# A projected history in place of copied tails, a rebuilt block attention, and another order in norm and FFN

## The diff under test

The normalised input gets 16 columns of history in front of each chunk (one VectorE copy a chunk), and the x projection computes 16 + T columns, so that history is projected again; the history tile and its two DMAs a channel tile are gone. In the attention, scores of the first 128 tokens are computed ahead of the V projection, the exponentials are transposed unweighted, and the product with V is multiplied by the reciprocal sums in PSUM; exponentials have two buffers, and the steps of successive groups interleave. The scaled norm offset is computed on ScalarE from a negated mean. In the FFN, the low-rank product of the second matrix comes after the first tile of W2, and its eviction is waited for just before it is used. All leads, margins and windows of `plan_order` are new (the leads of stream S, the windows and RELOAD are shown), so the order of steps on every engine differs. "..." stands for lines left out, of context too.

```diff
-            "S": (-132.263, -142.72, -125.884, -124.738, -115.12, -121.48),
...
+            "S": (-106.32, -118.167, -104.139, -96.043, -89.517, -109.433),
...
-            "S": (34.764, 50.485, 30.923, 35.837, 52.115, 47.655),
...
+            "S": (46.523, 60.381, 30.273, 46.585, 62.928, 52.201),
...
-            "S": (-103.329, -108.319, -120.169, -122.997, -90.919, -109.45),
...
+            "S": (-151.471, -156.558, -183.76, -163.777, -144.276, -163.868),
...
-    WINDOW = {"SP": 0.0, "POOL": 4.604, "DVE": 22.532, "ACT": 2.061, "PE": 0.0}
-    RELOAD = 2.917
+    WINDOW = {"SP": 0.0, "POOL": 4.032, "DVE": 39.532, "ACT": 4.438, "PE": 0.099}
+    RELOAD = 24.642
...
-    fxn = sb("fxn", [128, 8, TM], BF16)
+    fxb = sb("fxn", [128, 8, 16 + TM], BF16)
...
-    hist = sb("hist", [128, 16, 16], BF16)
...
+    fxn = fxb[:, :, 16:16 + TM]
...
-            def tails_in(c):
-                sl = c % 2
-                if c >= 2 or k > 1:
-                    sy.wait_ge(*sv("x4%d" % sl, *((k, c - 2) if c >= 2 else (k - 1, c + 14))))
-                if k > 1:
-                    sy.wait_ge(*sv("th%d" % sl, k - 1, c))
-                else:
-                    sy.wait_ge(*sv("azero", 4))
-                sy.dma_start(out=xh[:, sl, 0:16], in_=hist[:, c, :]).then_inc(*at("tf%d" % sl, k, c, by=16))
...
             def x4_first(c):
...
             def x4_load(c):
...
-                tails_in(c)
-                yield k, 0.4
...
-                sy.wait_ge(*sv("tf%d" % sl, k, c))
...
-                if k < NCH - 1:
-                    sy.dma_start(out=hist[:, c, :], in_=xh[:, sl, T:T + 16]).then_inc(*at("th%d" % sl, k, c, by=16))
-                yield k, 2.7
+                yield k, 2.3
...
             def xs_store(c):
...
+                    if k < NCH - 1:
+                        sy.wait_ge(*sv("fxh", k))
...
+            if k < NCH - 1:
+                ve.wait_ge(*sv("fm", k, "x", 15))
+                ve.tensor_copy(out=fxb[:, :, 0:16], in_=fxb[:, :, T:T + 16]).then_inc(*at("fxh", k))
+                yield k, 0.2
...
+                b0, b1 = pbank[(k, "q", 6)], pbank[(k, "q", 7)]
+                take((k, "sc", 0), 2, ("pc", k, 0), b0)
...
-                        take((k, "v", h, j), 1, ("ve", k, h, j))
-                for j in range(nt):
-                    take((k, "sc", j), 2, ("pc", k, j))
-                    take((k, "pv", j), 2, ("ra", k, "t", 0, j))
+                        take((k, "v", h, j), 1, ("ve", k, h, j), b1 + (h * nt + j) % 2)
+                take((k, "sc", 1), 2, ("pc", k, 1), b1)
+                take((k, "pv", 0), 2, ("ra", k, "t", 0, 0), b0)
+                take((k, "pv", 1), 2, ("ra", k, "t", 0, 1), b1)
+                if nt == 3:
+                    take((k, "sc", 2), 2, ("pc", k, 2), b0)
+                    take((k, "pv", 2), 2, ("ra", k, "t", 0, 2), b0)
...
-                take((k, "w" + st), 1, ("vs", k, st))
...
+    def p16(T, j):
...
+        return 24 * T + 2048 * (j % 2)
...
     def vector_P(ve):
...
+                ve.tensor_scalar(out=psn[:, 1, 0:nt], in0=pmv[:, 0:nt, 0:1].rearrange("p j o -> p (j o)"), scalar1=-1.0, scalar2=None,
+                                 op0=ALU.mult)
...
-                yield k, 0.5
-                ve.wait_ge(*sv("pr", k, st))
-                ve.scalar_tensor_tensor(out=psn[:, 1, 0:nt], in0=pmv[:, 0:nt, 0:1].rearrange("p j o -> p (j o)"), scalar=-1.0,
-                                        in1=psn[:, 0, 0:nt], op0=ALU.mult, op1=ALU.mult).then_inc(*at("prs", k, st))
-                yield k, 0.15
+                yield k, 0.6
...
             def adds_and_stats(st):
...
-                for j in range(nt):
+                def scores(j):
...
-                    p16 = hT[:, 24 * T:24 * T + 1024].rearrange("p (a t) -> p a t", a=16)
...
+                def sums(j):
...
-                    ve.reduce_sum(out=nmx[:, 1, :], in_=p16, axis=AX.X).then_inc(*at("sm", k, j))
-                    yield k, 1.15
+                    ve.reduce_sum(out=nmx[:, 1, :], in_=hT[:, p16(T, j):p16(T, j) + 1024].rearrange("p (a t) -> p a t", a=16),
+                                  axis=AX.X).then_inc(*at("sm", k, j))
...
+                    yield k, 1.3
...
+                def weighted(j):
+                    b = pb(k, "pv", j)
+                    o = PB[:, b:b + 2, :].rearrange("p b t -> p (b t)")
+                    ve.wait_ge(*sv("av", k, j))
...
-                    ve.tensor_mul(out=p16, in0=nmx[:, 2, :].rearrange("p (a o) -> p a o", o=1).to_broadcast((128, 16, 64)),
-                                  in1=p16).then_inc(*at("pnm", k, j))
+                    ve.tensor_mul(out=o.rearrange("p (c e t) -> p c e t", c=8, e=2), in0=o.rearrange("p (c e t) -> p c e t", c=8, e=2),
+                                  in1=nmx[:, 2, :].rearrange("p (e c o) -> p c e o", e=2, o=1).to_broadcast((128, 8, 2, 64))).then_inc(*at("pnm", k, j))
+                    yield k, 1.2
+                    ve.wait_ge(*sv("pnm", k, j))
+                    ve.tensor_add(out=XR[:, j, :], in0=XR[:, j, :], in1=o).then_inc(*at("ra", k, "t", 0, j))
+                    yield k, 1.2
...
+                yield from scores(0)
+                yield from sums(0)
+                yield from scores(1)
+                yield from weighted(0)
+                yield from sums(1)
+                if nt == 3:
+                    yield from scores(2)
+                    bn("t", 0, 0)
+                    bn("t", 1, 0)
...
-                    ve.wait_ge(*sv("av", k, j))
-                    b = pb(k, "pv", j)
-                    ve.tensor_add(out=XR[:, j, :], in0=XR[:, j, :], in1=PB[:, b:b + 2, :].rearrange("p b t -> p (b t)")).then_inc(*at("ra", k, "t", 0, j))
-                    yield k, 1.2
-                    if j >= 1:
-                        bn("t", 0, j - 1)
-                        bn("t", 1, j - 1)
-                        yield k, 1.3
+                    yield from weighted(1)
+                    yield from sums(2)
+                    bn("t", 0, 1)
+                    bn("t", 1, 1)
+                    yield k, 1.3
+                    yield from weighted(2)
+                else:
+                    bn("t", 0, 0)
+                    bn("t", 1, 0)
+                    yield k, 1.3
...
-                for n in ("x4%d", "th%d") if k < NCH - 1 else ("x4%d",):
-                    if c >= 2:
-                        ac.wait_ge(*sv(n % (c % 2), k, c - 2))
-                if k > 1 and c < 2:
+                if c >= 2:
+                    ac.wait_ge(*sv("x4%d" % (c % 2), k, c - 2))
+                elif k > 1:
...
-                    ac.wait_ge(*sv("th%d" % c, k - 1, c + 14))
-                ac.activation(out=xh[:, c % 2, 16:16 + T], in_=FB[:, fb_u(k, "x", c), 0:T], func=AF.Identity,
+                ac.activation(out=xh[:, c % 2, 0:16 + T], in_=FB[:, fb_u(k, "x", c), 0:16 + T], func=AF.Identity,
...
             def z_evict(c):
...
-                yield k, 0.7, "exp"
+                ac.wait_ge(*sv("pr", k, st_src[st]))
+                for j in range(nt):
+                    a = ac.activation(out=psn[:, 1, j:j + 1], in_=psn[:, 1, j:j + 1], func=AF.Identity, scale=psn[:, 0, j:j + 1])
+                a.then_inc(*at("prs", k, st_src[st]))
+                yield k, 0.8 + 0.2 * nt, "exp"
...
+            def exp_scores(j):
+                b = pb(k, "sc", j)
+                ac.wait_ge(*sv("sub", k, j))
+                if j >= 2:
+                    ac.wait_ge(*sv("tt", k, j - 2))
+                    ac.wait_ge(*sv("sm", k, j - 2))
+                ac.activation(out=hT[:, p16(T, j):p16(T, j) + 1024], in_=PB[:, b:b + 2, :].rearrange("p b t -> p (b t)"), func=AF.Exp,
+                              scale=0.125).then_inc(*at("ex", k, j))
+                yield k, 1.1, "exp"
...
+            def turned(j):
+                ac.wait_ge(*sv("tt", k, j))
+                if j >= 1:
+                    ac.wait_ge(*sv("av", k, j - 1))
+                ac.activation(out=hT[:, 24 * T + 1024:24 * T + 2048], in_=PB[:, pb(k, "sc", j), :].bitcast(BF16),
+                              func=AF.Copy).then_inc(*at("pc", k, j))
+                yield k, 1.1, None
...
-            for j in range(nt):
-                b = pb(k, "sc", j)
-                ac.wait_ge(*sv("sub", k, j))
-                if j >= 1:
-                    ac.wait_ge(*sv("tt", k, j - 1))
-                ac.activation(out=hT[:, 24 * T:24 * T + 1024], in_=PB[:, b:b + 2, :].rearrange("p b t -> p (b t)"), func=AF.Exp,
-                              scale=0.125).then_inc(*at("ex", k, j))
-                yield k, 1.1, "exp"
-                ac.wait_ge(*sv("tt", k, j))
-                if j >= 1:
-                    ac.wait_ge(*sv("av", k, j - 1))
-                ac.activation(out=hT[:, 24 * T + 1024:24 * T + 2048], in_=PB[:, b, :].bitcast(BF16), func=AF.Copy).then_inc(*at("pc", k, j))
-                yield k, 1.1, None
+                    if (h, j) == (1, 0):
+                        yield from exp_scores(0)
```

(153 more changed lines are left out.)

## The program it belongs to

```python
# Mamba: D 1024, ED 2048, 16 states, conv over 15 tokens
xz = xn @ W_in.T + b_in;  xin, z = xz[..., :ED], xz[..., ED:]
xc = silu(causal_depthwise_conv(xin, 15 taps) + conv_b)
dt_low, Bm, Cm = split(xc @ W_x.T, [64, 80])
delta = softplus(dt_low @ W_dt.T + b_dt)
h = h * exp(delta * A) + delta * B * xc      # scan over tokens, per channel and state
y = (sum(h * C) + xc * D_param) * silu(z);   x = x + layernorm(x) + y @ W_out.T + b_out
# attention: 16 heads of 64, each block of 64 tokens by itself
attn = softmax(q @ k.T / 8);  x = x + attn @ v
# FFN, twice: m1, m2 are products of 4 x 4 token rows, so of rank 4
h = gelu(x @ W1.T + scale * x @ m1.T + b1);  x = x + h @ W2.T + scale * h @ m2.T + b2
```

## Where the time went without the edit

| | before |
|---|---|
| median of the runs | 3060.19 us (3045.65 to 3184.95) |
| the profiled execution | 3061.31 us, span of its slowest core 3059.8 us |
| spans of the 8 cores | 3019.0 to 3059.8 us |
| mean granted clock of PE | 0.81 on every core |
| busy: PE, VectorE (DVE), ScalarE (ACT), GpSimd (POOL) | 66%, 70%, 56%, 15% of the span |
| DMA queues, share of 16 engines | 41.0% software (POOL), 28.6% hardware (SP) |
| chain that ended last, by engine | PE 36%, DMA 20%, ACT 14%, issue 11%, DVE 9%, SP's queue 9% |
| in that chain, history loads (xh<-hist) | 3% |

### Its profile

How to read it: one execution, slowest core, us unless ns; L and a number is a source line. 1 busy time by engine, 2 the same in 40 slices (tenths; PEclk the granted TensorE clock), 3 DMA queues, 4 the chain that set the end, 5 groups by cost and what they waited for, 6 DMA issues and landing times.

```text
span 3059.8 us, 53699 instructions; the slowest of 8 cores (3019.0 to 3059.8 us)
## 1 busy us (share of the span) xinstructions
PE 2025.8 (66%) x18464; PEld 1398.7 (46%) x18464; DVE 2152.4 (70%) x1811; ACT 1722.9 (56%) x2942; POOL 463.0 (15%) x870
## 2 busy tenths in 40 slices
PE   4326535445444868967969858879838689667858
PEld 3212213223223644644745635656624556446747
DVE  3468767468777878889976988787999778940120
ACT  2446744556445758667758658568647467630222
POOL 1121101112110211110112101211101111001211
PEclk8556767667675989988989979989958889778979
DMA  7786749689893988865877857877726757525646
GB/s 147 170 219 172 191 122 218 139 219 239 198 255 87 272 237 229 236 195 155 254 238 238 229 151 210 252 225 233 208 69 182 224 156 210 158 84 187 210 149 200
DMA packets 330396, 593.98 MB, mean 194 GB/s; under 512 B 57082, under 2 KB 200890, under 8 KB 330130
## 3 DMA queue, kind: packets, MB, share of 16 engines
q0 software_dynamic: 104096, 361.42, 41.0%
q1 hardware_dynamic: 226036, 229.13, 28.6%
HBM read 420.18 MB, written 70.42 MB: 160 GB/s over the span
## 4 chain that ended last, share of the span: by engine, by line
PE 36%; DMA 20%; ACT 14%; issue 11%; DVE 9%; SPq 9%; POOL 0%; DVEq 0%; ACTq 0%; POOLq 0%
PE PB L1586 16%; PE PB L1634 8%; ACT dA L1277 6%; DMA xh<-hist 3%; DMA XS<-d_xs 3%; DVE U L927 3%; PE PB L1671 3%; DMA d_win<-fw 2%; PE FB L1455 2%; SPq L475 2%; SPq L541 2%; DMA hT<-d_yg 2%; ACT L1277 2%; DVE U L943 2%; SPq L458 1%
## 5 line engine op out<-in xcount | busy, mean ns | idle before, releaser
L927 DVE TENSOR_TENSOR_SCAN U<-dA,U 128x3088 bf16<-128x3088 f32 (+1 forms) x192 | 1128.1, 5876 | 170.2 <-ACT dA L1277 170.0
L1277 ACT ACTIVATE dA<-DXR,cst_sb 128x384 f32<-128x384 f32 (+1 forms) x1536 | 742.3, 567 | 193.0 <-DVE U L927 111.1
L1586 PE MATMUL PB<-wp_sb,hT 128*128 128x256 bf16 x5120 | 608.4, 278 | 48.4 <-DMA hT<-d_yg 34.2
L1634 PE MATMUL PB<-xnP,wp_sb 128*128 128x384 bf16 (+1 forms) x3072 | 541.2, 325 | 70.7 <-ACT hT L1367 69.2
L1586 PEld LDWEIGHTS PB<-wp_sb,hT 128*128 128x128 bf16 x5120 | 509.6, 100 | 127.2 <-issue 57.4
L1634 PEld LDWEIGHTS PB<-xnP,wp_sb 128*128 128x128 bf16 x3072 | 311.5, 103 | 248.7 <-issue 112.5
L739 POOL DMA_DIRECT2D wp_sb<-d_wp x392 | 207.2, 529 | 1425.7 <-PE PB L1634 857.1
L911 DVE TENSOR_TENSOR U<-DXR,bcB_sb 128x3072 bf16<-128x3072 bf16 (+1 forms) x192 | 301.8, 1576 | 105.3 <-DMA DXR<-DX 93.9
L943 DVE TENSOR_TENSOR U<-U,bcC_sb 128x3072 bf16<-128x3072 bf16 (+1 forms) x192 | 302.4, 1575 | 0.1
L1455 PE MATMUL FB<-fxn,fw 128*128 128x384 bf16 (+1 forms) x1280 | 256.9, 353 | 58.0 <-ACT xs L1231 38.2
L1082 DVE TENSOR_TENSOR XR<-XR,PB 128x512 f32<-128x512 f32 x96 | 64.7, 681 | 320.6 <-PE PB L1591 320.6
(11 more groups left out here) (153 smaller groups left out, 2191.4 us busy)
## 6 DMA issues: line engine op xcount, KB each, us to landing
wp_sb<-d_wp POOLq DMA_DIRECT2D x392, 512.0 KB, 5.3
DXR<-DX SPq DMA_DIRECT2D x256, 288.0 KB, 5.9
fw<-d_win POOLq DMA_DIRECT2D x160, 256.0 KB, 5.1
wp_sb<-d_qv POOLq DMA_DIRECT2D x60, 512.0 KB, 6.0
x<-xh SPq DMA_DIRECT2D x256, 99.0 KB, 4.3
DXR<-DX SPq DMA_DIRECT2D x128, 192.0 KB, 4.3
wp_sb<-wp POOLq DMA_DIRECT2D x40, 512.0 KB, 14.0
d_wp<-wp_sb POOLq DMA_DIRECT2D x40, 512.0 KB, 12.4
```

What stands on the lines that cost most here:

```text
L927: ve.tensor_tensor_scan(out=u, data0=dA[:, p % 2, 0:8 * (T + 2)], data1=u, initial=0.0, op0=ALU.mult, op1=ALU.add).then_inc(*at("scan", p))
L1277: a = ac.activation(out=seg(dA, p % 2, T)[:, 4 * h + j, 2:T + 2], in_=DXR[:, p % 3, h, 0:T], func=AF.Exp, scale=Aq[:, col:col + 1])
L1586: m = te.matmul(out=PB[:, b, q2 * 256:(q2 + 1) * 256], lhsT=lhs(pc * 8 + kk, j), rhs=w[:, kk * 256:(kk + 1) * 256], start=(pc == 0 and kk ...
L1634: m = te.matmul(out=PB[:, b + i, 0:T], lhsT=w[:, i * 1024 + c * 128:i * 1024 + (c + 1) * 128], rhs=xnP[:, c, 0:T], start=(c == 0), stop=False)
```

## A guess before measuring

No engine is full while all streams run; the back-to-back post stream counts wherever scans leave room, and ends alone on PE. Gains 12 + 25 + 15 + 30 = 82 us give 2978 us, 8 times in 10 between 2905 and 3050.

## Timing with the edit

The kernel now needs 3.5% less time.

| | before | after |
|---|---|---|
| median of four executions | 3052.92 us (of the first three, 3060.19) | 2950.64 us |
| the profiled execution, its slowest core | 3059.8 us | 2946.1 us |
| spans of the 8 cores | 3019.0 to 3059.8 us | 2899.7 to 2946.1 us |
| mean granted clock of PE | 0.81 | 0.82 |

The ratio of after to before is 0.9652, with a 95% interval of 0.9554 to 0.9749: 3.5% faster, some 106 us.

A forecast was written before the change was run, and what follows sets the result against it.

The forecast's parts named there:

- Attention in the last chunk, 12 us forecast: Last chunk's attention: first block's maximum, subtraction and exponential go under the V projection, next block overlaps; 12 us off.
- Attention in the earlier chunks, 25 us: Earlier blocks' attention: about half of PE's 95.7 us wait for weighted probabilities goes, 45 us; scans let 25 through.
- FFN order and norm offsets, 5 us at the end and 10 before: FFNs and norms: low-rank product behind first W2 tiles, no second VectorE turn for the offset; about 2 us a half layer.
- History, 30 us: x projection: a quarter of PE's 186.3 us wait for shifted copies goes, 45 us, of which 30 reach the end.
- The rival, that the new static order would hold the scans longer (3070 us): All five engines: new order lengthens the scan loop's 170.0 us wait, gains given back, 3070 us; no chance of its own.

## Afterwards

### Why the prediction was right in its time and wrong in its sum

The time was forecast at 2978 us, in 2905 to 3050, and measured at 2950.64. The direction and the range held; the sum did not come together as written.

**The main cause.** The post stream's chunks follow one another and set the end. From before to after, its chunks 1 to 5 lost 111 us, and 107 of these are the stretch from the last q/k matmul to the attention's last addition (298 to 191 us over five chunks). Shortening them took two things at once, and it took a third for that to reach the end.

- The rebuilt attention alone, in the old order of steps, left 3 to 5 scans of stream S on VectorE inside each of the stretches of chunks 1 to 4, at 6.6 us each. The stretches stayed long, 312 us, and the kernel took 1.0025 of the time before.
- The old attention in the new order had only 1 or 2 scans inside, but VectorE stood idle for the serial attention. The stretches took 289 us, and the kernel 1.0043.
- A short stretch alone was not enough. With all computation changed and only the tables of the planner those of before, the stretches took 210 us and the kernel 1.0013: the post stream spent 249 us in chunks 1 to 4 between the load of the scans' output and its first matmul, 56 in the kernel after. With the attention alone and its order worked out anew, the stretches took 194 us and the kernel about 0.99: the FFNs, the wait for the scans' output and the output projection grew by 68 us.

So the gain needs the rebuilt attention, an order that keeps the scans out of the stretches and yet their output ahead of the post stream, and the projected history. All together took 0.9652.

**Attention in the last chunk, 12 us forecast: right.** The stretch there went from 33.1 to 21.7 us, 11.4 less. No scan runs beside it.

**Attention in the earlier chunks, 25 us: the term that was mis-sized.** It measured 95 us in the stretches of chunks 1 to 4 (264.5 to 169.2). The prediction took half of PE's 95.7 us of wait for weighted probabilities and let the scans swallow nearly half of that. It read the stretch as attention work slowed by scans; it was mostly scans, four of them with their products filling 40 of 66 us in chunk 3, and the order decides how many are in it.

**FFN order and norm offsets, 5 us at the end and 10 before: about right at the end, not isolated before.** In the last chunk, the time from the last W1 product to the last addition of the FFN went from 33.2 to 31.0 us in the first FFN and from 33.1 to 30.8 in the second, 4.5 us together. In chunks 1 to 4 the second FFN's part fell by 8 us (535.3 to 527.7), and the part from the load of the scans' output to the first q matmul of chunks 1 to 5 grew by 6 (862.7 to 868.5). Attention and new tables alone took 0.9927, and with norm and FFN added 0.9933, no difference beyond the intervals.

**History, 30 us: wrong as a term of a sum.** Alone, with the order worked out anew by the tables of before, it gave 0.35%. With the loads put back into the kernel after and the order kept, it took 3.0% longer, 76 us of that by the end of chunk 0's post stream, where single 4 KB loads of history held the chain of waits for 23 to 30 us. (That these loads are what costs the 76 us is read from the chain; no run shows it by itself.) Between before and after none of it shows there (1059 and 1073 us): in the new order chunk 0 ends no earlier, while the scans of chunk 1 end at 939 us (965 before, 992 with history loaded again, 1057 with the old tables). It is a condition of the gain, not a share of it.

**The rival, that the new static order would hold the scans longer (3070 us): wrong in sign.** VectorE's wait for the exponentials fell from 170.0 to 132.4 us (166 to 173 and 132 to 139 over the cores). The order was treated as a risk alone, while it was needed: with all computation changed and the planner's tables of before, the kernel took 1.0013 of before.

The step that failed is the adding of four independent gains. With the order kept, the old attention cost 4% and loaded history 3%, more together than the 3.5% that all of it brought. Shortening one stream leaves the other to wait for, so the parts count only together. That 82 us of forecast gain came near the 106 measured is partly luck: the earlier attention was taken 70 us too small, and the 30 us for history and most of the 10 for the earlier FFNs and norms hardly showed as terms. Two things stay open: attention, history and tables without norm and FFN were not run, and which entries of the tables matter was not tried.

### What to carry to other kernels

- Where streams share in-order engines, look at what lies between the steps of a slow stretch before making the steps themselves faster: here up to 40 of 66 us were another stream's scans, and a faster attention alone, in the old order, gave nothing.
- When streams are balanced, undo one part of a change with the order of steps held fixed. An order that is worked out anew mixes the part's own cost with a new arrangement: attention alone gave 1% in one and nothing in the other.
- A single part's missing gain does not mean that it is worth nothing: ask what the other stream waited for. And a shorter stretch does not mean a gain: four kernels here with stretches about as short as those of the kernel after, 183 to 202 us beside 191, were at most about 1% faster than before.

### What the runs showed of the hardware

How long a load of 4 KB inside SBUF took to land varied by more than ten times within one kernel (1.73 and 29.54 us in one chain of waits, with history loaded again in the order of after). In the kernel before, such a load (history, on SyncE's queue) took a median of 12.0 us to land between 440 and 900 us, beside loads of 512 KB on GpSimd's queue that took 14.5 us each, and 4.9 us between 1500 and 2700 us. In the same first window, 32 loads of 2 KB and 0.5 KB were issued from 556 to 576 us, where the DMA engines moved only 2 GB/s, and those took 1.7 us. The landing times of the kernel before, in the first and in the second window:

```profile
wp_sb<-wp POOLq DMA_DIRECT2D x35, 512.0 KB, 14.5
...
E<-hT SPq DMA_DIRECT2D x16, 2.0 KB, 1.7
...
xh<-hist SPq DMA_DIRECT2D x15, 4.0 KB, 12.0
```

```profile
xh<-hist SPq DMA_DIRECT2D x28, 4.0 KB, 4.9
```

The large neighbours alone do not set the time. With history loaded again in the order of after, the median in the first window (core 6) was only 5.2 us, beside large loads of 13.1 us, though single ones took up to 29.54 us:

```profile
wp_sb<-wp POOLq DMA_DIRECT2D x35, 512.0 KB, 13.1
...
xh<-hist SPq DMA_DIRECT2D x16, 4.0 KB, 5.2
```

The Trainium skill, in "DMA: Bandwidth & Descriptors", section "Queues, rings and completion order", says that each DMA engine goes round the queues that have work and drains a whole packet of one before it turns to the next. The 1.7 us without large transfers beside them and the longer times with them fit that; what sets a single load at 2 or at 29 us is not shown.
